# Attention rows: eight steps per row dealt out anew, and router products one row later

## The diff under test

The instructions stay the same; the steps that they are hung on, and with them the order in each engine's queue, change. The router product of a row is made one iteration later, at step 3, and emptied by VectorE at step 4; `weigh(i, 0)` goes from step 4 to step 5 and its `o_out` from step 5 to step 6. Waits follow the new order of use of `ps_o`. One iteration more is run at the end, and the six stores into `stacks` are issued in two parts with the row maxima between them.

```diff
-    for i in range(-3, B + 2):
+    for i in range(-3, B + 3):
 # stores (SyncE): stack(new), max_rows(nxt)
+                    stack_high(new)          # 4 of the 6 stores
                     max_rows(nxt)
+                    stack_low(new)           # the other 2
 # ScalarE
+                    if h == 1 and begins_group(here) and here.group > 0:
+                        normed_high(here.group)
-                    if h == 3 and done.exists:
+                    if h == 4 and done.exists:
                         normed(done)
-                    if h == 4 and done.exists:
+                    if h == 5 and begins_group(ahead) and ahead.group > 0:
+                        rstd_wide(ahead.group)
+                    if h == 6 and i.exists:
+                        o_out(i, 0)
+                    if h == 6 and done.exists:
                         norm2_hi(done)
-                    if h == 4 and begins_group(ahead) and ahead.group > 0:
-                        rstd_wide(ahead.group)
-                    if h == 5 and old.exists:
+                    if h == 6 and old.exists:
                         o_turned_out(old)
-                    if h == 5 and i.exists:
-                        o_out(i, 0)
-                    if h == 7 and begins_group(ahead) and ahead.group > 0:
-                        normed_high(ahead.group)
 # VectorE
-                    if h == 0 and done.exists:            stats(done)
-                    if h == 0 and begins:                 spread_terms(ahead.group)
+                    if h == 1 and begins:                 spread_terms(ahead.group)
+                    if h == 1 and done.exists:            stats(done)
-                    if h == 1 and done.exists:            aggregate(done)
-                    if h == 1 and new.exists:             low(new)
-                    if h == 1 and begins:                 variance_out(ahead.group)
-                    if h == 2 and scans:                  ends(scan.group)
-                    if h == 3 and scans:                  average_forward(scan.group)
+                    if h == 2 and begins:                 variance_out(ahead.group)
+                    if h == 2 and done.exists:            aggregate(done)
+                    if h == 2 and scans:                  ends; average_forward(scan.group)
+                    if h == 3 and new.exists:             low(new)
+                    if h == 4 and past.exists:            router_out(past)
                     if h == 4 and old.exists:             o_normed(old)
-                    if h == 4 and scans:                  average_backward(scan.group)
-                    if h == 5 and done.exists:            low(done)
-                    if h == 6 and begins:                 normed_inputs(ahead.group)
-                    if h == 7 and done.exists:            router_out(done)
+                    if h == 5 and scans:                  average_backward(scan.group)
+                    if h == 6 and done.exists:            low(done)
+                    if h == 7 and begins:                 normed_inputs(ahead.group)
 # TensorE, in weigh
                 if g == 0:
                     pe.wait_ge(s_vsb, row.count())
-                    if row.after(1):
+                    if row.after(3):
+                        pe.wait_ge(s_sgo, row.plus(-3).count())
+                    elif row.after(1):
                         pe.wait_ge(s_oev, row.plus(-1).count(2))
-                elif row.after(2):
-                    pe.wait_ge(s_sgo, row.plus(-2).count())
 # in router
-                    pe.wait_ge(s_oev, row.plus(2).count(2, 1))
+                    pe.wait_ge(s_oev, row.plus(2).count(2))
 # in its iteration
+                    if h == 3 and past.exists:            router(past)
-                    if h == 4 and i.exists:               weigh(i, 0)
-                    if h == 4 and done.exists:            turn_norm2(done)
-                    if h == 5 and old.exists:             turn_o(old)
-                    if h == 5 and begins:                 turn_rstd(ahead.group, ...)
+                    if h == 5 and i.exists:               weigh(i, 0)
+                    if h == 5 and done.exists:            turn_norm2(done)
+                    if h == 6 and old.exists:             turn_o(old)
+                    if h == 6 and begins:                 turn_rstd(ahead.group, ...)
-                    if h == 7 and done.exists:            router(done)
```

More of the change, by code:

```diff
@@ L327, in max_rows, with stack_high @@
                              mxt[:]).then_inc(s_mrow[row.slot], 16)
-            def stack(row):
+            def stack_high(row):
                 sp.wait_ge(s_qkh, row.count())
@@ L336, in stack, with stack_low @@
                                  parts[:, part, :]).then_inc(s_stack[row.slot], 16)
+            def stack_low(row):
                 sp.wait_ge(s_qkl, row.count())
@@ L390, in iteration @@
                 if new.exists:
-                    stack(new)
+                    stack_high(new)
                 if nxt.exists:
                     max_rows(nxt)
+                if new.exists:
+                    stack_low(new)
                 if begins_group(here) and here.group > 0:
@@ L596, in iteration @@
             def iteration(i):
-                ahead, new, nxt, old, done = (i.plus(k) for k in (6, 3, 1, -1, -2))
+                ahead, here, new, nxt, old, done = (i.plus(k) for k in (6, 5, 3, 1, -1, -2))
                 for h in range(NH):
@@ L785, in iteration @@
             def iteration(i):
-                scan, ahead, new, mid, nxt, old, done = (i.plus(k) for k in (7, 6, 3, 2, 1, -1, -2))
+                scan, ahead, new, mid, nxt, old, done, past = (i.plus(k) for k in (7, 6, 3, 2, 1, -1, -2, -3))
                 scans = begins_group(scan) and scan.group > 0
@@ L794, in iteration @@
                         max_parts(nxt)
-                    if h == 0 and done.exists:
+                    if h == 1 and begins:
+                        spread_terms(ahead.group)
+                    if h == 1 and done.exists:
                         dve.wait_ge(s_h2, done.count())
                         stats(done, lambda t: h_all[0:P, done.u, t * D:(t + 1) * D], st2, s_st2)
-                    if h == 0 and begins:
-                        spread_terms(ahead.group)
-                    if h == 1 and done.exists:
+                    if h == 2 and begins:
+                        variance_out(ahead.group)
+                    if h == 2 and done.exists:
                         dve.wait_ge(s_st2, done.count(NT))
                         aggregate(done, st2, mv2, ve2, s_ag2, s_ve2)
-                    if h == 1 and new.exists:
+                    if h == 2 and scans:
+                        ends(scan.group)
+                        average_forward(scan.group)
+                    if h == 3 and new.exists:
                         low(new, parts[:, 0:4:3, :], ps_qk[:, 0:2 * T].rearrange("p (a t) -> p a t", a=2),
                             parts[:, 1:3, :], s_qkh, s_qkl)
[L806 to L811, removed]
+                    if h == 4 and past.exists:
+                        router_out(past)
                     if h == 4 and old.exists:
                         o_normed(old)
-                    if h == 4 and scans:
+                    if h == 5 and scans:
                         average_backward(scan.group)
-                    if h == 5 and done.exists:
+                    if h == 6 and done.exists:
                         low(done, xt_all[:, done.index, 1, :], ps_qk[:, 0:T], xt_all[:, done.index, 0, :],
                             s_x2h, s_x2l)
-                    if h == 6 and begins:
+                    if h == 7 and begins:
                         normed_inputs(ahead.group)
-                    if h == 7 and done.exists:
-                        router_out(done)
             run_pipeline(iteration)
@@ L1011, in iteration @@
             def iteration(i):
-                ahead, new, mid, nxt, old, done = (i.plus(k) for k in (6, 3, 2, 1, -1, -2))
+                ahead, new, mid, nxt, old, done, past = (i.plus(k) for k in (6, 3, 2, 1, -1, -2, -3))
                 begins = begins_group(ahead) and ahead.group > 0
@@ L1032, in iteration @@
                         turn_max(nxt)
+                    if h == 3 and past.exists:
+                        router(past)
                     if h == 4 and old.exists:
                         turn_to_tokens(old)
-                    if h == 4 and i.exists:
+                    if h == 5 and i.exists:
                         weigh(i, 0)
-                    if h == 4 and done.exists:
+                    if h == 5 and done.exists:
                         turn_norm2(done)
-                    if h == 5 and old.exists:
+                    if h == 6 and old.exists:
                         turn_o(old)
-                    if h == 5 and begins:
+                    if h == 6 and begins:
```

(2 more changed lines are left out.)

## The computation

```python
h = tok(x)                                        # differences, W_ve, two running averages, W_lin
# attention on layernorm(h), 8 heads of 16
attn = softmax(q @ k.T / sqrt(hd) + bias)         # bias from the positions
h = h + (attn @ v).reshape(...) @ w_out.T + b_out
# router on n = layernorm(h)
scores = n @ attn_w + attn_b                      # token weights for the pooling
gates = softmax(pooled @ gate_w + gate_b)         # top 2 of 8 experts
h = h + sum_e gates[e] * gelu(gelu(n @ w1[e] + b1[e]) @ w2[e] + b2[e])
```

## The kernel as it stood

| what | value |
|---|---|
| time, median of 3 | 1064.39 us |
| the profiled execution, its own time | 1064.38 us |
| its span in the trace | 1062.2 us |
| TensorE busy | 1002.8 us, 94% |
| VectorE busy | 867.6 us, 82% |
| ScalarE busy | 750.1 us, 71% |
| GpSimd busy | 188.4 us, 18% |
| granted TensorE clock, mean | 0.97 |
| 100 to 200 us: TensorE, VectorE, ScalarE busy | 96.96, 86.00, 76.17 us |
| 400 to 500 us: TensorE, VectorE, ScalarE busy | 97.85, 86.26, 76.95 us |

### Its profile

The page is one execution under the profiler, slowest core; times in us unless marked ns, Lnnn a source line. Parts: engine busy times, 40 slices in busy tenths (PEclk is TensorE's granted clock), DMA queues, the critical chain, the costliest instruction groups (busy, mean ns, idle before and its releaser), DMA issues. The chain is left out here.

```text
span 1062.2 us, 29481 instructions
## 1 busy us (share of the span) xinstructions
PE 1002.8 (94%) x10088; PEld 821.1 (77%) x10088; DVE 867.6 (82%) x1979; ACT 750.1 (71%) x1839; POOL 188.4 (18%) x324
## 2 busy tenths in 40 slices
PE   3799999999999999999999999689999999999997
PEld 2577777777777777777777777368888888888886
DVE  6788888888888888888888886268888888888886
ACT  2277777777777777777777877357777777777775
POOL 4232232232231241241242121100000000000000
PEclk8599999999999999999999999779999999999999
DMA  2312322322322322322322221101111111111111
GB/s 51 95 50 78 89 57 75 89 60 73 91 59 75 90 60 73 89 62 73 86 63 75 79 68 32 36 5 48 48 50 48 46 47 49 50 48 46 47 50 40
DMA packets 115000, 65.03 MB, mean 61 GB/s; under 512 B 74632, under 2 KB 113808, under 8 KB 114860
## 3 DMA queue, kind: packets, MB, share of 16 engines
q1 hardware_dynamic: 114140, 62.94, 21.9%
q10 hardware_dynamic: 720, 0.20, 0.1%
HBM read 15.36 MB, written 16.38 MB: 30 GB/s over the span
## 5 line engine op out<-in xcount | busy, mean ns | idle before, releaser
L745 DVE TENSOR_REDUCE mx<-ps_s 125x2 f32<-125x500 f32 x512 | 333.1, 672 | 85.4 <-PE ps_s L911 83.4
L571 ACT ACTIVATE pt<-ps_st 125x500 f32<-125x500 f32 x512 | 296.7, 596 | 91.7 <-PE ps_st L938 89.7
L1146 ACT ACTIVATE hid<-ps_h,b_sel 128x250 f32<-128x250 f32 x512 | 198.1, 470 | 60.8 <-PE ps_h L1286 60.4
L936 PE MATMUL ps_st<-stacks 100*125 100x250 bf16 x1024 | 233.5, 280 | 1.0 <-ACT pt L571 0.3
L911 PE MATMUL ps_s<-stacks 96*125 96x250 bf16 x1024 | 201.0, 279 | 11.8 <-DVE mx L745 10.2
L938 PE MATMUL ps_st<-bf_consts 125*125 125x125 bf16 x1024 | 198.6, 220 | 0.0
L1286 PE MATMUL ps_h<-xt_all,ws 128*128 128x250 bf16 x1536 | 186.8, 271 | 0.0
L1296 PE MATMUL ps_e<-hid_h,ws 128*128 128x250 bf16 x1024 | 185.2, 270 | 0.2 <-DVE hid_l L1219 0.2
L936 PEld LDWEIGHTS ps_st<-stacks 100*125 100x125 bf16 x1024 | 140.2, 137 | 29.3 <-ACT pt L571 21.3
L1286 PEld LDWEIGHTS ps_h<-xt_all,ws 128*128 x1536 | 149.8, 98 | 16.0 <-issue 0.2
L1219 DVE TENSOR_TENSOR hid_l<-hid,hid_h 128x1000 bf16<-128x1000 f32 x128 | 153.7, 1201 | 4.5
(11 more groups left out here) (176 smaller groups left out, 1363.5 us busy)
## 6 DMA issues: line engine op xcount, KB each, us to landing
stacks<-parts SPq DMA_DIRECT2D x384, 62.5 KB, 2.6
h_rows<-h_all SPq DMA_DIRECT2D x64, 125.0 KB
h_ring<-h_rows SPq DMA_DIRECT2D x64, 125.0 KB
out_h<-out_sb SPq DMA_DIRECT2D x64, 125.0 KB
wf<-in_w SPq DMA_DIRECT2D x16, 256.0 KB, 3.4
xq_rows<-xq SPq DMA_DIRECT2D x48, 62.5 KB
xe_rows<-xe SPq DMA_DIRECT2D x48, 62.5 KB, 2.4
x_raw<-in_x SPq DMA_DIRECT2D x16, 125.0 KB, 3.6
```

Source lines behind the costliest of these rows:

```text
L571: act.activation(pt[0:P, h, :, :].rearrange("p a t -> p (a t)"), ps_st[h % 2][0:P, 0:NT * T], ACT.Exp, scale=LAMBDA).then_inc(s_exp, 1)
L745: dve.tensor_reduce(mx[0:P, h * NT:(h + 1) * NT], ps_s[h % 2][0:P, 0:NT * T].rearrange("p (a t) -> p a t", a=NT), AX_X, ALU.max).then_inc( ...
L936: pe.matmul(dst, head(1, row, h, ROWS_ALL, t * P, P), head(0, row, h, ROWS_ALL, 0, T), start=True, stop=True)
L1146: last = act.activation(hid[:, k, c, :], ps_h[2 * k + half][:, j * T:(j + 1) * T], ACT.Gelu, bias=b1_sel[:, c, k, b:b + 1])
```

## Expected

TensorE was taken to bound the attention phase. Each row gains 0.3 us and loses 1.1 us; with a microsecond or so in group rows, less overlap, 64 rows lose 40 to 55 us: 1108 us, range 1076 to 1128 us.

## Timing with the edit

Slower: a run takes 7.0% more time than it did.

The changed kernel takes 1138.92 us (median of 4 runs, 1138.51 to 1138.99) against 1064.42 us: ratio 1.0698, 95% interval 1.0680 to 1.0717. It is 74.5 us slower. The forecast said slower, 1108 us, with 1128 us as the top of its range.

The account below looks back on a forecast made before the run.

Parts of the forecast that it names:

- TensorE bounds the phase: Attention phase: TensorE sets the time, an ordinary row taking 9.33 us.
- 0.3 us of old waits: Ordinary row, mostly step 4: TensorE's waits for VectorE, 0.3 us, which at best go.
- the forecast's 9.0 us: Ordinary row before the change: about 9.0 us of its 9.33 us put down to TensorE's own queue.
- The wait for `ot`, 0.7 us: Step 7: projection waits for ScalarE's last copy in step 6, ready after 2.0 us, TensorE there after 1.3 us.
- The wait for the router's sums, 0.4 us: Step 5: weigh(i, 0) waits for VectorE to empty ps_o at 3.8 us; TensorE arrives after 3.4 us.
- A net loss of 0.8 us an ordinary row: Attention rows: each gains 0.3 us from old waits gone and loses 1.1 us to the two new waits.
- with another microsecond or so in the rows that carry a group's work, less what overlaps: Attention phase: extra loss in group rows, reduced for overlap, giving 40 to 55 us over 64 rows.
- The rival way: Attention phase: ScalarE and VectorE get ahead of both new waits, only old waits vanish, 1035 us; chance of faster 0.10.

## Afterwards

### Why the forecast had the right sign and mechanism and too small a time

The main cause: two waits of TensorE that the new order puts into the rows of the attention phase. (A row is one of its 64 iterations, of eight steps; an ordinary row carries no group's work, and a group is four rows.) The projection in step 7 waits 0.66 us for the copy of `ot`, which ScalarE makes last of four instructions in step 6, and `weigh` in step 5 waits 0.33 us for VectorE to copy the router's sums out of `ps_o`, behind the maximum of step 4. Making the `ot` copy right after the exponential shortened the ordinary row by 0.54 us (kernel 1138.9 to 1111.1 us). Emptying the router's sums ahead of that maximum shortened it by 0.34 us (to 1122.3 us). Both together gave 0.88 us, from 10.18 to 9.30 us. Against 9.33 us before the change, this is the whole loss of an ordinary row; 0.85 us in each of 64 rows is about 54 of the 74.5 us. With both copies moved the kernel took 1090.8 us, 48 us less than the changed kernel, though more rows ran at half clock.

The second cause is a group's VectorE work, placed one step later or, for the forward average, ahead of the router copy: with this alone put elsewhere the kernel took 1098.7 us, 40.2 us less. The two come to more than 74.5 us since the rest of the new order is a gain: with both taken away the kernel took 1047.6 us, 16.8 us less than before the change. The other moves, the divided stores among them, were not undone one by one; that run leaves no loss for them to explain.

- That TensorE bounds the phase: held. That the new order frees an ordinary row of 0.3 us of old waits: missed. With both new waits gone, but for 0.1 us, the row is 9.30 us, so only 0.03 us was won, and the forecast's 9.0 us was too low for TensorE's own queue in this order. What the order can win lies in the rows with a group's work: with both waits gone and that work moved as well, four rows took 1.19 us less than before the change.
- The wait for `ot`, 0.7 us: 0.66 us in the trace. From the start of step 6 the projection was forecast after 2.0 us and starts after 1.97 us. Taking the wait away returned 0.54 us, as 0.1 us of it remains.
- The wait for the router's sums, 0.4 us: 0.33 us in the trace, 0.34 us returned. The end of the copy was forecast at 3.8 us from the start of step 2; it ended after 3.74 us and `weigh` started after 3.88 us; but TensorE itself arrives after 3.55 us, not 3.4 us.
- A net loss of 0.8 us an ordinary row: 0.85 us. That it came so close is partly luck: the gain was 0.03 and not 0.3 us, and the two waits returned 0.88 and not 1.1 us.
- The step that failed is the sum, "with another microsecond or so in the rows that carry a group's work, less what overlaps", 40 to 55 us. The row terms alone are 64 x 0.8 = 51 us, and a microsecond for each of 15 groups makes 66 us. The deduction for overlap, 11 to 26 us, had no row behind it, and the measured loss without the clock's part is about 65 us. A group of four rows lost 4.27 us, which is 3.4 us for its four rows and 0.87 us more, 13 us in all. In the row with the averages `weigh` waits 0.92 us by the trace, since the forward average stands in VectorE's queue ahead of the router copy. In the row that begins a group TensorE waits 0.88 us for `variance_out`, one step later than before. The 0.87 us are net of what the new order wins in a group's rows: with these places alone moved, a group took 2.05 us less at full clock.
- Put at nothing in the forecast: the clock. In three rows that begin a group TensorE was granted 1.2 instead of 2.4 GHz for 6.8 us, right behind a stretch in which it had been busy 1.92 of 3 us; 2.87 us each, 8.6 us together. A fourth had it for 3.4 us, about 1.3 us more. With these and the group term the sum is 54 + 13 + 10 = 77 us, beside a measured 74.5 us; the first rows lost some 3 us less than the others. With the group work alone put elsewhere there was no half clock in the phase.
- The rival way, in which both waits are hidden and the kernel ends at 1035 us: it did not happen, but it marks what the new order can give. With both waits taken away and the group's work moved, the kernel took 1047.6 us, 1.6% less than before the change and not the 2.8% less of that rival.

The Trainium skill, Perfetto Trace Analysis, Optimization Strategy, says to find the gaps on the engine that bounds and which instruction updates the semaphore it waits on. The trace agrees: the two copies named as releasers of 25.2 and 29.4 us of TensorE's idle time are the two that paid when moved. The same page of the Trainium skill, under Identifying the Most-Contended Engine, holds that matmul busy share is no good measure of how close TensorE is to its limit. This case agrees: with the same instructions the busy time itself grew from 1002.8 to 1022.4 us, so the share fell by 4 points only, from 94% to 90%, for a time that is 7% longer.

Open: which of the rows that begin a group are hit by half clock. With both new waits gone but the late group work kept, nine rows had it and not four, though TensorE waited less. Busy time ahead of the fall does not tell them apart, 1.92 us in a hit row and 1.93 us in the same 3 us of one that was not hit. But the hit rows recur evenly, the last three of the changed kernel five groups apart each time (221.9 us), and in every run the clock fell 5.4 to 6.7 us after the row's first step began. So where a row falls in time may decide it; no run here shifts the rows alone.

### What to carry to other kernels

Evening out the work of each step does not help an engine that bounds unless each result that it needs still leaves the helping engine's queue in time: count, from the step where an input becomes ready, every instruction that stands ahead of the one awaited in that in-order queue, and compare with the bounding engine's own arrival. Put the instruction that the bounding engine waits for first among those of its step, and copies that free a shared bank ahead of the next long operation. When the count is made, add the terms as they stand, rare rows included, and take nothing off for overlap without a row that shows it.

### What the hardware showed that was not expected

Short waits can halve TensorE's clock in a row in which it is otherwise busy (10.53 of 11.80 us). In the kernel before, a wait of 0.38 us in the row that begins a group and one of 0.59 us in the row after it never did it. With only two VectorE operations one step later, the waits in the row that begins a group were 0.39 and 0.88 us, 1.3 us after each other, and five of 14 such rows got 3.4 us at 1.2 GHz, which cost about 1.55 us each. Waits of 0.33 and 0.66 us in every row, with the group's work early, never did it: 1.00 granted over 594 us. Nor did a single wait of 0.92 us, in the row with the averages of the changed kernel, with 0.66 us two steps later. So it is the two waits close together that go with the fall; that their distance is what counts is argued from these rows, as no run changes the distance alone.

The Trainium skill, TensorE: Matmul & The Clock Gate, A second HAM failure mode: psum-queue depth-cycling, tells of a kernel in which short idle times between groups of matmuls make the clock swing between its two levels. The traces agree, with the swings in the rows that begin a group alone, 30 such rows over five kernels.

The cost is a little under half of the stretch at the low clock: 3.16 us for 6.8 us with the router's sums emptied earlier, and 2.87 us in the changed kernel, where the wait of `weigh` in that row, 0.23 us by the trace, is gone from the hit rows.
